# Two of eight squares of attention 1 moved from ScalarE to GpSimd, with new queue orders, in a four-layer kernel

## The chip, the core and the metric

One core of a Trainium2 chip runs the whole kernel. The metric is device time in microseconds.

## The reference, cut to what matters

```python
x = x + _L0_attn_ref(_layernorm(x), ...)   # softmax attention: "a0"
x = x + _L0_ffn_ref(_layernorm(x), ...)    # eight routed experts: "f0"
x = x + _L1_attn_ref(_layernorm(x), ...)   # attention 1: "a1"
x = x + _L1_ffn_ref(_layernorm(x), ...)    # fp4 feed-forward: "f1"
# in _L1_attn_ref, scores of [16 heads, 256, 256] for each sequence
scores = scores - alibi_slopes[None, :, None, None] * jnp.abs(distance)[None, None]
scores = jnp.where(distance[None, None] > 0, jnp.float32(-10000.0), scores)
s = scores / (jnp.abs(scores) + 1.0)
p = ((s + 1.0) * 0.5) ** power[0]
probs = p / (p.sum(axis=-1, keepdims=True) + EPS)
```

x is 32 sequences of 256 tokens with 128 features, in fp32. power is 2.

## The kernel before, in words

A loop body handles six sequences at a time, each in another stage. In body i sequence i+3 is loaded and normalised, i+2 (nn) gets q and k, i+1 (nx) its row maxima, i (a0) runs attention 0, i-1 (f0) the experts, i-2 (a1) attention 1, i-3 (t1) the end of attention 1 and the start of the fp4 layer, i-4 (f1) the rest of that layer. Thirty-two sequences thus make 39 bodies, the first and last ones thinner. Each engine has its own queue, written out by hand in the order of its `body` function, and runs it strictly in that order. Semaphores link the queues.

Attention works on 8 pairs of heads. For pair p of a1, TensorE makes the scores (scores1, lines 503 and 506) in one of two PSUM tiles SC. ScalarE forms abs (a1_abs, line 809), then a logarithm and an exponential that make the reciprocal (a1_rcp, lines 815 and 817). VectorE forms g (g_pair, line 1126), which frees the scores' tile. ScalarE squares g in place (square, line 822), GpSimd masks the square (prob_pair and mask, line 1421), and TensorE multiplies two pairs at a time with V (values, line 543) once both are ready. PT of a1 has four buffers, so g_pair 4 waits for values 0. For a0 ScalarE takes the exponential (exp_pair, line 802) of scores0, which start at line 500.

Around them stand, on TensorE: gates (584), ups (594) and downs (604) of the experts, max_pair (473), f1_gate (611), f1_up (617), f1_turn (629), f1_project (636), route (576), turn_max (488), turn_x (437), turn_out (552), turn_normalised (564), project (570), make_qk and make_v (445 to 457). On VectorE: read_max (1095), hidden (1218), combine (1224), normalise (1135 to 1141), residual, norm (1053), rest (1069), split (1077 and 1080), quant_x and quant_h with ten steps each (957 to 974). On ScalarE: copy_out (826), copies of xT, onT and hT (784, 830, 853), route_exp (839). On GpSimd: weigh (1443), apply_norm (1400 to 1407), add_bias (1415), keep_x2 and keep_x3. SyncE issues the DMAs and is not touched.

## Time and profile before

| | us |
|---|---|
| median of 3 runs | 1988.17 |
| lowest, highest | 1987.51, 1990.83 |
| the profiled execution | 1988.28 |
| its span on the core | 1986.5 |
| TensorE busy (matmuls) | 1625.8 |
| VectorE busy | 1438.9 |
| ScalarE busy | 1385.1 |
| GpSimd busy | 762.5 |

Times within a profile count from the start of its span. One instruction's row gives its start, its length, the engine, the line of the kernel, what it writes and reads, and in square brackets the idle time before it with what ended it. "xN" means that N such instructions are merged in the row. A granted clock of 1.00 is 2.4 GHz and 0.50 is 1.2 GHz.

### The profile page before, as it was taken

The numbers are of one execution on the slowest core, as the hardware profiler recorded it, in microseconds if no ns is written. First come the engines' busy times: TensorE is split into PE (matmuls) and PEld (weight loads), VectorE is DVE, ScalarE is ACT, GpSimd is POOL, SyncE is SP. The second block draws the span as 40 slices with busy tenths as digits, with TensorE's granted clock in tenths as the row PEclk, the third lists the DMA queues.
The fourth block names the chain that finished last, engine by engine and source line by source line (L and its number), as shares of the span: only waits on it lengthen the run. The fifth ranks groups of instructions, "written<-read, shape, count | busy, mean of one in ns | idle before, by whom it ended". The sixth has DMA issues, their size and how long they took to land. (4 is left out here: it accounts for less than half of the span.)

```text
span 1986.5 us, 40320 instructions
## 1 busy us (share of the span) xinstructions
PE 1625.8 (82%) x12813; PEld 978.1 (49%) x12813; DVE 1438.9 (72%) x3615; ACT 1385.1 (70%) x2059; POOL 762.5 (38%) x1008
## 2 busy tenths in 40 slices
PE   0267889898998889888998889889999889888644
PEld 0135455555555555555555555555555555555422
DVE  5545678778778877877778787877877877776644
ACT  1034777777777877777777877877777787777662
POOL 1013344444344344444344434444434443334311
PEclk9978777888878877888888877888888877788766
DMA  2112121222222211222212222122212222111100
GB/s 63 47 35 81 64 63 61 75 76 64 65 68 74 62 64 51 74 74 71 62 64 75 69 64 64 53 74 75 66 62 70 75 64 62 50 49 49 49 27 9
DMA packets 106087, 122.30 MB, mean 62 GB/s; under 512 B 19940, under 2 KB 89220, under 8 KB 101928
## 3 DMA queue, kind: packets, MB, share of 16 engines
q1 hardware_dynamic: 106024, 121.52, 19.6%
q8 instruction: 32, 0.52, 0.1%
q14 instruction: 31, 0.25, 0.0%
HBM read 90.79 MB, written 29.62 MB: 61 GB/s over the span
## 5 line engine op out<-in xcount | busy, mean ns | idle before, releaser
L802 ACT ACTIVATE work<-sc 128x768 f32<-128x768 f32 x256 | 207.5, 811 | 213.1 <-PE sc L506 211.7
L1095 DVE TENSOR_REDUCE mx<-max_scores 128x6 f32<-128x768 f32 x256 | 244.5, 955 | 135.5 <-PE max_scores L479 130.2
L1443 POOL TENSOR_TENSOR work<-work,wts_all 128x512 f32<-128x512 f32 x128 | 221.4, 1740 | 291.2 <-DVE work L1218 277.1
L1421 POOL TENSOR_SCALAR_AFFINE_SELECT work<-work 128x512 f32<-128x512 f32 x256 | 164.2, 647 | 349.8 <-ACT work L822 346.2
L809 ACT ACTIVATE work<-sc,mhalf 128x768 f32<-128x768 f32 x256 | 228.2, 891 | 94.8 <-PE sc L506 92.9
L1126 DVE SCALAR_TENSOR_TENSOR work<-sc,work 128x768 f32<-128x768 f32 x256 | 242.7, 952 | 63.3 <-ACT work L817 38.4
L543 PE MATMUL ot<-work,V_a 128*32 128x256 f32 (+1 forms) x4096 | 256.2, 382 | 0.8 <-POOL work L1421 0.8
L503 PE MATMUL sc<-QS_a,KS_a 64*128 64x256 bf16 x1024 | 160.7, 311 | 113.3 <-DVE work L1126 83.7
L817 ACT ACTIVATE work<-work 128x768 f32<-128x768 f32 x256 | 215.8, 843 | 8.1
L815 ACT ACTIVATE work<-work 128x768 f32<-128x768 f32 x256 | 215.9, 844 | 1.1
L822 ACT ACTIVATE work<-work 128x768 f32<-128x768 f32 x256 | 210.4, 834 | 0.3 <-DVE work L1126 0.2
L1400 POOL TENSOR_SCALAR veps<-mv 128x2 f32<-128x2 f32 x128 | 25.5, 199 | 479.9 <-DVE mv L1057 478.8
L543 PEld LDWEIGHTS ot<-work,V_a 128*32 128x32 f32 x4096 | 120.6, 122 | 115.9 <-issue 76.4
L473 PE MATMUL max_scores<-causal,identb 128*128 128x256 bf16 x512 | 132.5, 353 | 39.9 <-DVE mx L1095 37.0
L503 PEld LDWEIGHTS sc<-QS_a,KS_a 64*128 64x128 bf16 x1024 | 50.4, 95 | 226.8 <-DVE work L1126 124.7
L604 PE MATMUL sc<-Wd,work 128*128 128x128 f32 x1024 | 148.4, 288 | 0.4 <-DVE work L1218 0.4
L594 PE MATMUL sc<-xT,Wu 128*128 128x256 f32 x512 | 141.6, 399 | 1.3 <-ACT work L848 1.0
L604 PEld LDWEIGHTS sc<-Wd,work 128*128 128x128 f32 x1024 | 124.3, 192 | 21.6 <-issue 20.9
L584 PE MATMUL sc<-xT,Wg 128*128 128x256 f32 x512 | 126.5, 392 | 2.1 <-DVE work L1126 2.1
L506 PE MATMUL sc<-QS_a,KS_a 64*128 64x128 bf16 x1024 | 126.0, 243 | 0.0
L1218 DVE TENSOR_TENSOR work<-sc,work 128x512 f32<-128x512 f32 x128 | 87.5, 685 | 47.5 <-PE sc L594 47.5
L1407 POOL TENSOR_SCALAR xh<-x_a,mv,rstd 128x128 f32<-128x128 f32 x128 | 107.1, 842 | 16.1 <-POOL rstd L1402 16.1
(184 smaller groups left out, 3301.8 us busy)
## 6 DMA issues: line engine op xcount, KB each, us to landing
wts_all<-wts_dram SPq DMA_DIRECT2D x32, 1024.0 KB, 4.9
parts_a<-qkp_a SPq DMA_DIRECT2D x128, 192.0 KB, 2.1
QS_a<-parts_a SPq DMA_DIRECT2D x128, 96.0 KB
KS_a<-parts_a SPq DMA_DIRECT2D x128, 96.0 KB
QS_a<-parts_a SPq DMA_DIRECT2D x128, 64.0 KB
KS_a<-parts_a SPq DMA_DIRECT2D x128, 64.0 KB
x_in<-in_x SPq DMA_DIRECT2D x32, 128.0 KB, 2.1
QS_a<-parts_a SPq DMA_DIRECT2D x128, 32.0 KB
```

The costliest lines, as they stand in the source:

```text
L503: mm(o[:, j, 0:T], k[j][:, 0:P], q[j][:], start=not masked, stop=not masked, skip_group_check=True, tile_position=(HALF * j, 0))
L543: last = mm(o[:, 0:cols], V[a][:, t, h, :], src, start=g % 2 == 0 and t == 0, stop=g % 2 == 1 and t == 1, tile_position=(0, c), skip_group ...
L604: last = mm(SC[0][:, t, 0:D], hg[:, e, t * P:(t + 1) * P], Wd[:, e, :], start=e == 0, stop=e == E - 1)
L802: A(PT["a0"][p % RING0][:], SC[1][:, :, 0:BLK], ACT.Exp, scale=DH ** -0.5).then_inc(at["a0", "p_exp"], 1)
L809: A(r, SC[(p + 1) % 2][:, :, 0:BLK], ACT.Abs, bias=mhalf[:, 0:1]).then_inc(s_abs, 1)
L815: A(r, r, ACT.Ln, bias=1.0).then_inc(s_log, 1)
L817: A(r, r, ACT.Exp, scale=-1.0).then_inc(s_rcp, 1)
L822: A(z, z, ACT.Square).then_inc(s_gg, 1)
L1095: V_.tensor_reduce(mx3[:, 2 * p:2 * p + 2, :], MX[:, :, 0:BLK].rearrange("p j (b k) -> p j b k", k=P), AX.X, ALU.max).then_inc(s_max_read, 1)
L1126: V_.scalar_tensor_tensor(PT["a1"][p % RING1][:], SC[(p + 1) % 2][:, :, 0:BLK], 0.5, rcp[p % RRING][:], ALU.max, ALU.mult).then_inc(s_g, 1)
L1421: return G.affine_select(out=z, in_=z, compare_op=ALU.is_ge, fill=fill, base=0, pattern=[[0, 2], [0, 2], [1, P]], channel_multiplier=-1)
L1443: G.tensor_tensor(z, z, wts_all[:, :, 2 * u:2 * u + 2].rearrange("p t e -> p e t"), ALU.mult).then_inc(s_weighed, 1)
```

## The change

Pairs 0, 1, 2, 4, 5 and 6 are still squared by ScalarE (the list ON_ACT). For pairs 3 and 7 GpSimd masks g itself and multiplies it with itself, in two instructions with a semaphore between them. Their masks wait for g instead of for the square. The queues of TensorE, ScalarE, VectorE and GpSimd get other orders inside the same body. The setup step quantise_weights moves to the end of the body before. A function split on GpSimd is added and not called; it is left out below.

```diff
--- before.py
+++ after.py
@@ -45,6 +45,8 @@
 A1_SCALE = 16.0 / DH ** 0.5
 
 G_MASKED = float((np.float32(-10000.0) / np.float32(10001.0) + np.float32(1.0)) * np.float32(0.5))
+
+ON_ACT = (0, 1, 2, 4, 5, 6)
 GG_MASKED = float(np.float32(G_MASKED) * np.float32(G_MASKED))
 
 LEAD, LAG = 3, 4
@@ -224,7 +226,8 @@
         s_rcp = sem("a1_reciprocal_ready")
         s_g = sem("a1_g_ready")
         s_gg = sem("a1_g_squared")
-        s_gm = sem("a1_g_masked")
+        s_gm = sem("a1_square_masked")
+        s_gm1 = sem("a1_g_masked")
         x2_copied = sem("x_f0_kept")
         x3_copied = sem("x_a1_kept")
         s_routed = sem("f0_routed")
@@ -646,38 +649,37 @@
                     turn_x(2, a1, MB)
                 if active(f0):
                     gates(f0, 1)
-                if active(a1):
-                    make_qk("a1", a1, par)
                 if active(nn):
                     turn_x(0, nn, MA)
+                if active(a1):
+                    make_qk("a1", a1, par)
                 if active(a0):
                     scores0(a0, par, 0)
-                if active(f0):
-                    ups(f0, 0)
+                if active(t1):
+                    values("a1", t1, 3)
                 if active(nn):
                     make_qk("a0", nn, par)
-                if active(t1):
-                    values("a1", t1, 3)
                 if isinstance(i, int) and i == -1:
                     turn_fp4_weights()
+                if active(f0):
+                    ups(f0, 0)
+                if active(a1):
+                    make_v("a1", a1, par)
                 if active(a0):
                     scores0(a0, par, 1)
-                if active(a1):
-                    make_v("a1", a1, par)
                 if active(f0):
                     ups(f0, 1)
+                if active(a0):
+                    scores0(a0, par, 2)
                 if active(t1):
                     turn_out("a1", t1)
-                if active(a0):
-                    scores0(a0, par, 2)
                 if active(f0):
                     ups(f0, 2)
                 if active(a0):
                     scores0(a0, par, 3)
+                    values("a0", a0, 0)
                 if active(t1):
                     turn_normalised("a1", t1)
-                if active(a0):
-                    values("a0", a0, 0)
                 if active(f0):
                     ups(f0, 3)
                 if active(a0):
@@ -689,25 +691,25 @@
                     scores0(a0, par, 5)
                 if active(f0):
                     downs(f0, 0)
+                if active(nx):
+                    max_pair(nx, odd, 0)
                 if active(a0):
                     scores0(a0, par, 6)
+                    values("a0", a0, 2)
                 if active(f0):
                     downs(f0, 1)
-                if active(nx):
-                    max_pair(nx, odd, 0)
                 if active(a0):
                     scores0(a0, par, 7)
                 if active(f0):
                     downs(f0, 2)
+                if active(nx):
+                    max_pair(nx, odd, 1)
                 if active(a1):
                     scores1(a1, par, 0)
-                if active(nx):
-                    max_pair(nx, odd, 1)
-                if active(a0):
-                    values("a0", a0, 2)
+                if active(f0):
+                    downs(f0, 3)
+                if active(a0):
                     values("a0", a0, 3)
-                if active(f0):
-                    downs(f0, 3)
                 if active(a1):
                     scores1(a1, par, 1)
                 if active(a0):
@@ -716,17 +718,17 @@
                     scores1(a1, par, 2)
                 if active(a0):
                     turn_normalised("a0", a0)
+                if active(nx):
+                    max_pair(nx, odd, 2)
+                if active(a0):
                     project("a0", a0)
-                if active(nx):
-                    max_pair(nx, odd, 2)
                 if active(a1):
                     scores1(a1, par, 3)
                 if active(nx):
                     make_v("a0", nx, odd)
+                    max_pair(nx, odd, 3)
                 if active(a1):
                     scores1(a1, par, 4)
-                if active(nx):
-                    max_pair(nx, odd, 3)
                 if active(t1):
                     turn_x(3, t1, MB)
                 if active(nx):
@@ -741,22 +743,21 @@
                     values("a1", a1, 0)
                 if active(nx):
                     max_pair(nx, odd, 6)
+                if active(a0):
+                    route(a0)
                 if active(a1):
                     scores1(a1, par, 6)
                 if active(nx):
                     max_pair(nx, odd, 7)
-                if active(a0):
-                    route(a0)
                 if active(a1):
                     scores1(a1, par, 7)
                 if active(f1):
                     f1_turn(f1, 0)
+                    f1_turn(f1, 1)
                 if active(nx):
                     turn_max(nx)
                 if active(a1):
                     values("a1", a1, 1)
-                if active(f1):
-                    f1_turn(f1, 1)
                 if active(t1):
                     f1_gate(t1)
                 if active(f1):
@@ -888,34 +889,33 @@
                     copy_out("a0", a0)
                 if active(a1):
                     a1_abs(a1, 1)
+                    a1_abs(a1, 2)
                     square(a1, 0)
-                    a1_abs(a1, 2)
                 if active(a0):
                     copy_onT("a0", a0)
                 if active(a1):
                     a1_rcp(a1, 1)
                     a1_rcp(a1, 2)
+                    a1_abs(a1, 3)
                     square(a1, 1)
-                    a1_abs(a1, 3)
-                    square(a1, 2)
                     a1_rcp(a1, 3)
                     a1_abs(a1, 4)
                 if active(t1):
                     copy_xT(3, t1, MB)
                 if active(a1):
+                    square(a1, 2)
                     a1_rcp(a1, 4)
                     a1_abs(a1, 5)
                 if active(a0):
                     copy_xT(1, a0, MB)
                 if active(a1):
                     a1_rcp(a1, 5)
+                    square(a1, 4)
                     a1_abs(a1, 6)
-                    square(a1, 3)
                 if active(a0):
                     route_exp(a0)
                 if active(a1):
                     a1_abs(a1, 7)
-                    square(a1, 4)
                 if active(f1):
                     f1_copy_hT(f1, 0)
                 if active(a1):
@@ -934,7 +934,6 @@
                     f1_silu_gate(t1)
                 if active(a1):
                     square(a1, 6)
-                    square(a1, 7)
                 if active(f0):
                     copy_xT(2, f0, MB)
                 if active(a0):
@@ -1262,21 +1261,22 @@
                     f1_quant_h(f1, 2)
                     f1_quant_h(f1, 3)
                     f1_quant_h(f1, 4)
+                if active(a1):
+                    rest("a1", a1)
+                if active(f1):
                     f1_quant_h(f1, 5)
                 if active(a1):
-                    rest("a1", a1)
                     split("a1", a1, 1)
+                if active(f1):
+                    f1_quant_h(f1, 6)
+                if active(a1):
                     split("a1", a1, 2)
                 if active(f1):
-                    f1_quant_h(f1, 6)
+                    f1_quant_h(f1, 7)
                 if active(f0):
                     hidden(f0, 0)
-                if active(f1):
-                    f1_quant_h(f1, 7)
                 if active(a1):
                     copy_v("a1", a1)
-                if isinstance(i, int) and i == -1:
-                    quantise_weights()
                 if active(t1):
                     normalise("a1", t1)
                 if active(f0):
@@ -1290,27 +1290,28 @@
                     residual("a1", t1, odd)
                 if active(nn):
                     rest("a0", nn)
+                if active(t1):
+                    norm(3, t1)
                 if active(f1):
                     f1_quant_h(f1, 9)
-                if active(t1):
-                    norm(3, t1)
                 if active(nx):
                     read_max(nx, 0)
+                    read_max(nx, 1)
+                if active(t1):
+                    f1_quant_x(t1, 0)
+                    f1_quant_x(t1, 1)
                 if active(nn):
                     split("a0", nn, 1)
-                if active(nx):
-                    read_max(nx, 1)
-                if active(t1):
-                    f1_quant_x(t1, 0)
-                    f1_quant_x(t1, 1)
+                if active(t1):
                     f1_quant_x(t1, 2)
+                if active(f0):
+                    combine(f0)
+                if active(t1):
                     f1_quant_x(t1, 3)
-                if active(f0):
-                    combine(f0)
+                if active(a1):
+                    g_pair(a1, 0)
                 if active(t1):
                     f1_quant_x(t1, 4)
-                if active(a1):
-                    g_pair(a1, 0)
                 if active(a0):
                     normalise("a0", a0)
                 if active(t1):
@@ -1332,10 +1333,10 @@
                     read_max(nx, 2)
                 if active(a1):
                     g_pair(a1, 2)
+                if active(t1):
+                    f1_quant_x(t1, 9)
                 if active(a0):
                     norm(1, a0)
-                if active(t1):
-                    f1_quant_x(t1, 9)
                 if active(nx):
                     copy_v("a0", nx)
                     read_max(nx, 3)
@@ -1364,9 +1365,12 @@
                     g_pair(a1, 7)
                 if active(a0):
                     route_weights(a0, 1)
-                    route_weights(a0, 2)
+                if isinstance(i, int) and i == -2:
+                    quantise_weights()
                 if active(f1):
                     f1_residual(f1)
+                if active(a0):
+                    route_weights(a0, 2)
 
             run_bodies(dve, body)
 
@@ -1414,6 +1418,14 @@
                 pool.wait_ge(x_ready[1], count(n - 2))
                 G.tensor_tensor(xb[par][:], X[0][:], bo[:, None, :].to_broadcast([P, TT, D]), ALU.add).then_inc(xb_ready, 1)
 
...
             def mask(z, fill):
 
                 settle(pool)
@@ -1421,17 +1433,28 @@
                 return G.affine_select(out=z, in_=z, compare_op=ALU.is_ge, fill=fill, base=0,
                                        pattern=[[0, 2], [0, 2], [1, P]], channel_multiplier=-1)
 
-            gg_masked = pool.to_reg(GG_MASKED)
+            g_masked, gg_masked = pool.to_reg(G_MASKED), pool.to_reg(GG_MASKED)
 
             def prob_pair(n, p, square):
 
-                pool.wait_ge(s_gg, count(n, PAIRS, p + 1))
                 z = PT["a1"][p % RING1]
+                if p not in ON_ACT:
+                    pool.wait_ge(s_g, count(n, PAIRS, p + 1))
+                    mask(z[:], g_masked).then_inc(s_gm1, 1)
+                    rest = [k for k in range(PAIRS) if k not in ON_ACT]
+                    pool.wait_ge(s_gm1, count(n, len(rest), rest.index(p) + 1))
+                    if square:
+                        ins = G.tensor_tensor(z[:], z[:], z[:], ALU.mult)
+                    else:
+                        ins = G.tensor_tensor(z[:], z[:], pw[:, :, None].to_broadcast([P, 2, BLK]), ALU.pow)
+                    ins.then_inc(at["a1", "p_ready"], 1)
+                    return
+                pool.wait_ge(s_gg, count(n, len(ON_ACT), ON_ACT.index(p) + 1))
                 if square:
                     mask(z[:], gg_masked).then_inc(at["a1", "p_ready"], 1)
                 else:
                     mask(z[:], gg_masked).then_inc(s_gm, 1)
-                    pool.wait_ge(s_gm, count(n, PAIRS, p + 1))
+                    pool.wait_ge(s_gm, count(n, len(ON_ACT), ON_ACT.index(p) + 1))
                     G.tensor_tensor(z[:], z[:], pw_half[:, :, None].to_broadcast([P, 2, BLK]),
                                     ALU.pow).then_inc(at["a1", "p_ready"], 1)
 
@@ -1477,11 +1500,12 @@
                     prob_pair(a1, 0, square)
                 if active(a0):
                     apply_norm(1, a0)
+                if active(a1):
+                    prob_pair(a1, 1, square)
+                    prob_pair(a1, 2, square)
                 if active(nn):
                     add_bias(nn, par)
                 if active(a1):
-                    prob_pair(a1, 1, square)
-                    prob_pair(a1, 2, square)
                     prob_pair(a1, 3, square)
                     prob_pair(a1, 4, square)
                 if active(e3):
```

## Rows read from the trace of the kernel before

**Rows 1.** The page, part 1: busy time, share and instructions of each engine.

```profile
PE 1625.8 (82%) x12813; PEld 978.1 (49%) x12813; DVE 1438.9 (72%) x3615; ACT 1385.1 (70%) x2059; POOL 762.5 (38%) x1008
```

**Rows 2.** Busy time of each engine and granted clock (PEclk) in two stretches.

```profile
core 0: us, PE busy (x) PEld busy (x) DVE busy (x) ACT busy (x) POOL busy (x), PEclk, DMA share, GB/s
942.00:953.00 11.00, 9.86 (x71) 4.25 (x71) 8.70 (x31) 8.85 (x16) 2.99 (x6) 0.50 0.11 34
1110.00:1112.00 2.00, 1.93 (x22) 0.65 (x18) 1.42 (x2) 1.81 (x3) 0.00 (x0) 0.68 0.35 111
```

**Rows 3.** Timeline of TensorE: start us, us, line, operation, count, wait before.

```profile
925.42 0.28 PE L503 MATMUL sc<-QS_a,KS_a 64*128 64x256 bf16 x2
...
925.69 0.39 PE L473 MATMUL max_scores<-causal,identb 128*128 128x256 bf16 x2
...
926.28 1.51 PE L543 MATMUL ot<-work,V_a 128*32 128x256 f32 x32
927.72 1.16 PE L604 MATMUL sc<-Wd,work 128*128 128x128 f32 x8
...
929.67 0.66 PE L552 MATMUL ot<-ident,ots_a 128*128 128x128 f32 x4
...
940.85 0.69 PE L437 MATMUL mm_b<-ident,xh 128*128 128x128 f32 x2 [0.22 <-POOL xh L1407]
...
942.88 1.51 PE L543 MATMUL ot<-work,V_a 128*32 128x256 f32 x16
...
952.95 2.07 PE L611 MATMUL max_scores<-WguT,xT 128*128 128x352 f32 x4 [0.24 <-ACT mT L797]
...
981.63 1.51 PE L543 MATMUL ot<-work,V_a 128*32 128x256 f32 x32
...
1008.30 2.68 PE L611 MATMUL max_scores<-WguT,xT 128*128 128x352 f32 x4 [0.24 <-ACT mT L797]
...
1038.13 1.51 PE L543 MATMUL ot<-work,V_a 128*32 128x256 f32 x32
...
1107.80 0.69 PE L437 MATMUL mm_b<-ident,xh 128*128 128x128 f32 x2 [0.22 <-POOL xh L1407]
...
1109.83 1.51 PE L543 MATMUL ot<-work,V_a 128*32 128x256 f32 x16
...
1119.16 2.52 PE L611 MATMUL max_scores<-WguT,xT 128*128 128x352 f32 x4
```

**Rows 4.** Timeline of VectorE in the same body.

```profile
926.39 0.96 DVE L1095 TENSOR_REDUCE mx<-max_scores 128x6 f32<-128x768 f32 x1 [1.26 <-PE max_scores L479]
...
930.46 0.18 DVE L1135 COPY rden_a<-ot 128x32 f32<-128x32 f32 x1
...
936.91 0.48 DVE L1053 BATCH_NORM_STATS2 stats<-x_a 128x6 f32<-128x128 f32 x2
...
937.71 0.39 DVE L974 TENSOR_TENSOR xh<-qv,qsc 128x256 f32<-128x256 f32 x1
```

**Rows 5.** Timeline of GpSimd in the same body.

```profile
939.22 1.58 POOL L1407 TENSOR_SCALAR xh<-x_a,mv,rstd 128x128 f32<-128x128 f32 x2 [0.24 <-POOL rstd L1402]
```

**Rows 6.** Timeline of ScalarE in the same body.

```profile
925.88 0.90 ACT L809 ACTIVATE work<-sc,mhalf 128x768 f32<-128x768 f32 x1 [0.63 <-PE sc L506]
...
928.43 0.57 ACT L826 COPY ots_a<-ot 128x512 f32<-128x512 f32 x1
...
946.01 0.90 ACT L809 ACTIVATE work<-sc,mhalf 128x768 f32<-128x768 f32 x1 [1.12 <-PE sc L506]
946.81 0.83 ACT L822 ACTIVATE work<-work 128x768 f32<-128x768 f32 x1
...
957.77 1.57 ACT L822 ACTIVATE work<-work 128x768 f32<-128x768 f32 x2
```

**Rows 7.** The weigh product, line 1443: minimum, median, maximum ns.

```profile
L1443 POOL TENSOR_TENSOR work<-work,wts_all x128: 1505/1525/2032, 153.3 to 1861.3; 128x512 f32<-128x512 f32 x128
```

**Rows 8.** The last step of quant_h on VectorE, line 974: minimum, median, maximum.

```profile
L974 DVE TENSOR_TENSOR hq<-qv,qsc x32: 881/2080/2165, 311.0 to 1976.5; 128x704 f32<-128x704 f32 x32
```

More of the change, by code:

```diff
@@ L1292, in body @@
                     rest("a0", nn)
+                if active(t1):
+                    norm(3, t1)
                 if active(f1):
                     f1_quant_h(f1, 9)
-                if active(t1):
-                    norm(3, t1)
                 if active(nx):
                     read_max(nx, 0)
-                if active(nn):
-                    split("a0", nn, 1)
-                if active(nx):
                     read_max(nx, 1)
@@ L1305, in body @@
                     f1_quant_x(t1, 1)
+                if active(nn):
+                    split("a0", nn, 1)
+                if active(t1):
                     f1_quant_x(t1, 2)
-                    f1_quant_x(t1, 3)
                 if active(f0):
@@ L1415, in add_bias, with split @@
                 G.tensor_tensor(xb[par][:], X[0][:], bo[:, None, :].to_broadcast([P, TT, D]), ALU.add).then_inc(xb_ready, 1)
+            def split(a, n):
+                pool.wait_ge(at[a, "rest_ready"], count(n))
+                pool.wait_ge(at[a, "parts_kept"], 16 * count(n - 1, 2))
+                settle(pool)
+                G.tensor_copy(qkp[a][:, 1], qkr[a][:]).then_inc(at[a, "split_step"], 1)
+                pool.wait_ge(at[a, "split_step"], count(n))
+                G.tensor_tensor(qkp[a][:, 2], qkr[a][:], qkp[a][:, 1], ALU.subtract).then_inc(at[a, "parts_ready"], 1)
             def mask(z, fill):
```

19 lines of the change are left out of this document (10 added, 9 removed).

## The prediction

> **What bounds the kernel now.** I first read the busy shares of the page: TensorE 82%, VectorE 72%, ScalarE 70%, GpSimd 38% [rows 1]. No share is near 100%, so the limit changes with the place in the loop body. Next I read TensorE's timeline over one body. From its f1_gate to the end of downs 3 it issues with no gap, mostly at 2.4 GHz (granted clock 1.00). From there to the next f1_gate it has gaps and the clock is 0.50, that is 1.2 GHz, for most of the time [rows 2]. I use three markers on TensorE: the f1_gate (G), values of a0 groups 2 and 3 (V), and values of a1 group 0 (W). G to G is (1119.16 - 952.95) / 3 = 55.40 us [rows 3], and some 30 bodies hold all stages.
>
> G to V is work of TensorE alone. It takes 981.63 - 952.95 = 28.68 us in one body and 1038.13 - 1008.30 = 29.83 us in the next, where the clock stayed low for longer after G: f1_gate itself took 2.68 us there and 2.07 here [rows 3].
>
> V to W, 942.88 - 926.28 = 16.60 us, is a chain through VectorE and ScalarE [rows 3]. Before it ends, VectorE goes from normalise (930.46) to norm 1 (936.91) without idle, GpSimd turns that into xh (939.22), and TensorE waits 0.22 us for it at 940.85, with W three steps later [rows 3, 4, 5].
>
> W to G takes 952.95 - 942.88 = 10.07 us where the clock is 0.50 throughout, and 1119.16 - 1109.83 = 9.33 us where it comes back midway (0.68 over 1110 to 1112) [rows 2, 3]. The mean of the two is 9.70. ScalarE waits 1.12 us for scores 6 there, then squares pair 3 and pair 4 [rows 6]. So two squares lie in this stretch, and only here can a lighter ScalarE shorten the body.
>
> **Part 1, the squares.** ScalarE loses 2 x 0.83 us in each body: pair 3 (946.81) and pair 7, the second of the two squares in the row at 957.77 [rows 6]. Pair 7's square lies beside the gap-free TensorE stretch and is worth nothing. Pair 4's square moves from after abs 7 into the 1.12 us wait before abs 6 [rows 6]. On TensorE route moves ahead of scores 6, and the second f1_turn ahead of turn_max. I walk it at the low clock with the steps of this trace. From the start of W, values 1.44, max 6 1.04, route 0.95, scores 6 0.43, max 7 0.98, scores 7 0.45 and the first f1_turn 0.87 give 6.2. The copy of hT on ScalarE no longer queues behind two squares, so the second f1_turn follows 0.7 later and takes 0.9, turn_max 0.3, values 1.4: 9.4 us instead of 10.07. The walk has one property that the kernel before lacks: from xh of norm 1 to the end of the first f1_turn, some 8 us, TensorE has no gap.
>
> In the body with the better clock, TensorE had been without a gap from 1107.80 to about 1111.4 when it rose [rows 2, 3]. I therefore expect the clock to rise inside the 8 us in nearly every body. Route, max 7, scores 7 and the turn then cost about half, until ScalarE's abs 7, hT and two logarithm-exponential pairs bound the rest: 8.4 to 8.9 us, so I take 8.65, which is 1.05 less than 9.70. The Trainium skill (TensorE: Matmul & The Clock Gate, What's actually happening) says that the gate sets the rate by how busy the engine has recently been. By that rule the longer gap-free run helps, and without it the sum would have 9.4 here; the trace agrees in the two bodies compared.
>
> **Part 2, the order ahead of W.** Values 2 (half of the 1.44 us from 926.28 to 927.72) and max 1 (926.28 - 925.69 = 0.59) now stand ahead of scores1 0, so it starts 1.3 us later, 1.2 after a present wait of 0.1 for the last exp. abs 0, log, exp and copy_out follow it as a chain on ScalarE: (928.43 - 925.88) + 0.58 = 3.13 us [rows 6]. copy_out thus ends at 927.1 + 3.1 = 930.2, turn_out moves from 929.67 to 930.3, and normalise from 930.46 to 931.05 [rows 3, 4]. From there VectorE is full to norm 1, and the last step of quant_x (0.3) now comes first: norm 1 at 931.05 + 6.45 + 0.3 = 937.8 instead of 936.91, so W comes 0.9 later [rows 4, 5]. Moving downs 3 ahead of values 3 would hide combine, but the read of max 1 (now 926.75 instead of 926.39) and five small steps of VectorE stand ahead of combine, which stays at 928.9.
>
> **Part 3, the order from G to V.** TensorE's set of work is the same and it has no gap, so I cost the moves of turn_x 0, make_qk, values 3 of t1, ups, make_v and max 0 at nothing. The cover is the waits of ScalarE for scores in this stretch. One is used up, by an estimate: values 3 of t1 and make_v now stand ahead of scores0 1, which comes 0.5 us later, and scores0 2 then waits about 0.15 for its exp. The bounds are 0 and the 0.5. The moves of rest, split and quant_h give VectorE 0.5 us of idle and delay hidden 0 by about a microsecond; ups 2 is not due before that. In the two bodies above the clock rose after G. If in half of the bodies it is up at G already, G to V is nearer to 28.3 than to 29.2 there, a mean gain of 0.45 [rows 3].
>
> **Part 4, GpSimd.** It gets two multiplications of 128 x 768. No row has that shape; the nearest, of 128 x 512, takes 1525 ns at the median [rows 7], so by size 2.3 us. The longest of 128 x 512 took 2032 ns, so the bounds are 1.5 and 3.0 us [rows 7]. Pair 3's product ends about 3 us after W and is first needed 7 us after it. Pair 7's ends about 8.6 us after G and values 3 of t1 comes at 10.9. Both are hidden; what is queued behind them (mask 4, keep_x3) is due later still.
>
> VectorE and GpSimd can hold each other up: quant_h's last step takes 881 ns at the least but 2080 at the median, where it starts beside a weigh product, and the weigh products themselves range from 1505 to 2032 ns [rows 7, 8]. The Trainium skill (SBUF — State Buffer, Who interferes with whom) says that a VectorE instruction with two SBUF inputs and a GpSimd instruction that reads SBUF lock each other out for the whole instruction. By that rule the product of pair 7 could hold quant_h's product with qinv for up to 2.3 us; the trace agrees in the two spreads named. In the walk this step starts at G + 10.7, after the product has ended, so nothing is added.
>
> quantise_weights moves from the start of body -1 to the end of body -2, with no active VectorE step between the two places: nothing. The spread of the weights starts some 0.5 us later after f1_residual and is not late.
>
> **The sum.** Per body +0.90 (W later) + 0.15 (exp) - 1.05 (W to G) - 0.45 (clock after G) = -0.45 us; times 28 is -13. Two drain bodies with little TensorE work, where ScalarE is full, give another -2. The profiled execution took 1988.28 us (span 1986.5 and 1.8 around it), 0.1 above the median of 1988.17, so the forecast is 1988 - 14 = 1974 us.
>
> **Rivals.** (a) The clock stays low between W and G. Then the terms are +0.90 + 0.15 - 0.30, with nothing gained after G: +0.7 us per body, 20 in all, 2007 us. It decides where the granted clock is 0.50 from W to G in most bodies. For it speaks that in body 952.95 4.5 us without a gap, from 940.85 on, brought no rise [rows 2, 3]. (b) The products come too late: if pair 7's starts later than G + 8.4, it holds quant_h and then rest and make_v of a1. A microsecond per body less the gain is +0.55, 2003 us. Against it stands a slack of two microseconds. (c) ScalarE bounds more than I see and the whole 1.66 us comes back in 30 bodies: -50 us, 1938. Against it stand its waits for TensorE. (d) The head's loss and the tail's gain cancel, or the split hides as before: 1988.
>
> **Chances.** Forecast 0.47, (a) 0.25, (b) 0.08, (c) 0.08, (d) 0.12. A measurement of this kernel can tell about 0.2% (4 us) from no change. Faster: 0.47 + 0.08 = 0.55; same 0.12; slower 0.25 + 0.08 = 0.33. The range takes in (a) and (b) with their spread and most of the way to (c): with W to G at 8.0, G to V at 28.3 in all bodies and W only 0.5 later, each body gains 1.5 us, 1946. So 1946 to 2010; the faster cases alone span 1946 to 1984.
>
> **What would show it.** Right: G to W 0.6 us longer than the 45.8 of now (29.2 and 16.6); a granted clock of 1.00 somewhere between W and G in most bodies; W to G 8.4 to 8.9 us; squares 3 and 7 gone from ScalarE and no wait of TensorE on a GpSimd product. Wrong: W to G of 9.4 at clock 0.50, TensorE waits on the products, or quant_h steps of over 2 us at G + 10.7. The weakest step is the clock, then the place of scores1 0.

## The result, and the profile after

| | before | after |
|---|---|---|
| median, us | 1989.55 | 1995.09 |
| lowest, highest | 1987.24, 1993.21 | 1992.49, 1998.43 |
| the profiled execution | 1988.28 | 1994.5 |
| TensorE busy | 1625.8 | 1604.0 |
| VectorE busy | 1438.9 | 1420.4 |
| ScalarE busy | 1385.1 | 1343.3 |
| GpSimd busy | 762.5 | 842.6 |

The kernels ran in turn, eight times each. The ratio of after to before is 1.0029, with a 95% interval of 1.0018 to 1.0040: the change makes the kernel 0.3% slower. The forecast was 1974 us, 14 us faster. The time lies in its range of 1946 to 2010 us, and the sign is wrong.

This is the busy part of the page of after; it answers to [rows 1].

```profile
PE 1604.0 (80%) x12813; PEld 986.2 (49%) x12813; DVE 1420.4 (71%) x3615; ACT 1343.3 (67%) x1995; POOL 842.6 (42%) x1072
```

Every engine but GpSimd is busy for less time, and the span is longer, so the loss is in waits or in the order. I measured the bodies of both traces between the markers G and W of the prediction, with the start of downs 0 and of a0's project (line 573 in after) as two more. V can't serve here, since values 2 and 3 no longer stand side by side in after. These are the means over the steady bodies, in us; which bodies are taken as the first and the last moves a mean by up to 0.05:

| stretch | before | after | change |
|---|---|---|---|
| G to downs 0 | 23.44 | 22.97 | -0.47 |
| downs 0 to project | 11.95 | 12.60 | +0.65 |
| project to W | 10.35 | 10.91 | +0.56 |
| W to G | 9.72 | 9.23 | -0.49 |
| body | 55.46 | 55.71 | +0.25 |

Twenty-eight bodies at +0.25 make 7 us; the medians differ by 5.5. The two profiled executions differ by 6.2 us of span: 2.0 come before the first f1_gate of a full body (288.61 and 290.63), 6.6 in the 25 bodies behind it, and the last bodies give 2.4 back.

**W to G.** TensorE's timeline of after, from the xT of norm 1 through W (949.16) to the next G (958.39):

```profile
947.13 0.69 PE L440 MATMUL mm_b<-ident,xh 128*128 128x128 f32 x2 [0.69 <-POOL xh L1411]
...
949.16 1.51 PE L546 MATMUL ot<-work,V_a 128*32 128x256 f32 x16
...
951.57 1.02 PE L579 MATMUL mm_b<-Wr,xT 128*128 128x8 f32 x4
952.52 0.40 PE L506 MATMUL sc<-QS_a,KS_a 64*128 64x256 bf16 x2
...
954.28 0.88 PE L632 MATMUL mm_b<-ident,hq 128*128 128x128 f32 x3
955.77 0.90 PE L632 MATMUL mm_b<-ident,hq 128*128 128x128 f32 x3 [0.62 <-ACT hqT L855]
956.61 0.41 PE L491 MATMUL max_scores<-identb,mparts 128*48 128x128 bf16 x2
```

No row between 947.13 and the first f1_turn (954.28) has a wait in brackets, so the gap-free run of 8 us that I had walked is there. The granted clock over it is the next thing to read. The windows of the same stretch (columns: us, then the busy time of TensorE, of its weight loads, VectorE, ScalarE and GpSimd with their instructions, the granted clock, the share of the DMA engines, GB/s):

```profile
947.00:950.00 3.00, 2.87 (x20) 1.08 (x24) 1.17 (x2) 2.67 (x5) 2.92 (x6) 0.50 0.32 105
950.00:953.00 3.00, 3.00 (x27) 1.57 (x20) 2.49 (x4) 1.89 (x3) 1.37 (x2) 0.50 0.15 44
953.00:958.00 5.00, 4.38 (x32) 2.18 (x34) 4.03 (x21) 4.67 (x9) 0.37 (x1) 0.50 0.00 0
958.00:961.00 3.00, 3.00 (x24) 2.03 (x14) 2.90 (x9) 2.95 (x8) 2.27 (x4) 0.76 0.03 8
```

The clock stays at 0.50, 1.2 GHz, right through and rises only behind G. W to G takes 9.23 us in every steady body, and the clock is 0.50 from W to G in all of them. Before, W to G took 9.3 us in the bodies where the clock came back midway and 10.07 where it did not [rows 3]. After is thus shorter than both, at the low clock alone.

**Downs 0 to W.** The head of the chain, on TensorE of after:

```profile
931.18 0.38 PE L476 MATMUL max_scores<-causal,identb 128*128 128x256 bf16 x2
931.50 0.23 PE L479 MATMUL max_scores<-KS_a,QS_a 48*128 48x128 bf16 x2
931.56 0.27 PE L482 MATMUL max_scores<-KS_a,QS_a 48*128 48x256 bf16 x2
931.67 0.28 PE L506 MATMUL sc<-QS_a,KS_a 64*128 64x256 bf16 x2
...
935.30 0.66 PE L555 MATMUL ot<-ident,ots_a 128*128 128x128 f32 x4 [0.72 <-ACT ots_a L827]
...
937.20 0.44 PE L567 MATMUL mm_b<-ident,on_a 128*128 128x128 f32 x2 [0.94 <-DVE on_a L1140]
...
940.98 0.28 PE L506 MATMUL sc<-QS_a,KS_a 64*128 64x256 bf16 x2 [2.02 <-DVE work L1125]
...
944.53 0.69 PE L440 MATMUL mm_b<-ident,xh 128*128 128x128 f32 x2 [1.32 <-DVE V_a L1087]
```

Scores1 0 (931.67) stands behind max 1, as the order says. Its chain on ScalarE ends in the wait of 0.72 us of turn_out, and normalise makes TensorE wait 0.94 more. Next, VectorE ahead of norm 1, and GpSimd beside it:

```profile
942.57 0.71 DVE L973 TENSOR_TENSOR xh<-qv,qsc 128x256 f32<-128x256 f32 x1
943.20 0.47 DVE L1052 BATCH_NORM_STATS2 stats<-x_a 128x6 f32<-128x128 f32 x2
```

```profile
942.35 0.65 POOL L1433 TENSOR_SCALAR_AFFINE_SELECT work<-work 128x512 f32<-128x512 f32 x1
944.28 0.19 POOL L1404 TENSOR_SCALAR veps<-mv 128x2 f32<-128x2 f32 x1 [1.28 <-DVE mv L1056]
```

The last step of quant_x (942.57) stands ahead of norm 1 (943.20) and takes 0.71 us. It starts while GpSimd's mask of pair 0 (942.35 to 943.00) runs. The summary of this step over all its occurrences (least, median and most, in ns) is, in before and then in after:

```profile
L974 DVE TENSOR_TENSOR xh<-qv,qsc x32: 390/393/424, 273.8 to 1960.1; 128x256 f32<-128x256 f32 x32
```

```profile
L973 DVE TENSOR_TENSOR xh<-qv,qsc x32: 411/709/718, 275.8 to 1967.2; 128x256 f32<-128x256 f32 x32
```

The same instruction on the same data went from 393 to 709 ns, and now it lies on the path. The Trainium skill (SBUF — State Buffer, Who interferes with whom) has the rule that a VectorE instruction with two SBUF inputs contends with a GpSimd instruction that reads SBUF, and that the contention is an exclusive lock. The trace agrees that the two hold each other up: the mask of 0.65 us had run for 0.22 when the step began, and of the 0.43 us that it still ran the step lost 0.32.

**G to downs 0** became 0.47 us shorter, with the clock rising behind G as before. These are ups 2 and its neighbours, in before and then in after:

```profile
914.12 0.22 PE L506 MATMUL sc<-QS_a,KS_a 64*128 64x128 bf16 x2
914.27 1.13 PE L594 MATMUL sc<-xT,Wu 128*128 128x256 f32 x4
915.25 0.39 PE L500 MATMUL sc<-causalT,identb 128*128 128x256 bf16 x2
```

```profile
919.17 0.66 PE L555 MATMUL ot<-ident,ots_a 128*128 128x128 f32 x4
919.66 1.03 PE L597 MATMUL sc<-xT,Wu 128*128 128x256 f32 x4
920.53 0.38 PE L503 MATMUL sc<-causalT,identb 128*128 128x256 bf16 x2
```

Ups behind bf16 scores holds TensorE for 915.25 - 914.27 = 0.98 us, and behind the fp32 turn_out for 920.53 - 919.66 = 0.87, with a granted clock of 1.00 in both. Fp32 work follows bf16 work five times between G and downs 0, in before as in after, so the number of changes is the same. What differs is the work that stands behind them: three of the four ups before, one of the four after. Values of 16 matmuls hold TensorE for 0.79 us behind either kind.

**The products.** GpSimd's product of 128 x 768 in one body, and over all bodies (least, median and most, in ns):

```profile
949.63 1.47 POOL L1447 TENSOR_TENSOR work<-work 128x768 f32<-128x768 f32 x1
```

```profile
L1447 POOL TENSOR_TENSOR work<-work x64: 1465/1466/1478, 228.0 to 1950.3; 128x768 f32<-128x768 f32 x64
```

It is 1.47 us, where I had estimated 2.3. No engine waits for a product in the steady bodies; in the whole trace TensorE waits for one once, 1.9 us.

### The profile page after: what moved, and what is told of

The parts are those of the page before. It is cut to its first block and busy times, and to the rows that moved or that the text cites. A ratio compares the mean times of both kernels' runs of the same rounds, so it can differ in the third digit from the quotient of the medians.

```text
span 1992.7 us, 40369 instructions
## 1 busy us (share of the span) xinstructions
PE 1604.0 (80%) x12813; PEld 986.2 (49%) x12813; DVE 1420.4 (71%) x3615; ACT 1343.3 (67%) x1995; POOL 842.6 (42%) x1072
## 5 line engine op out<-in xcount | busy, mean ns | idle before, releaser
L1466 POOL TENSOR_TENSOR work<-work,wts_all 128x512 f32<-128x512 f32 x128 | 207.6, 1632 | 289.3 <-DVE work L1217 281.6
L1404 POOL TENSOR_SCALAR veps<-mv 128x2 f32<-128x2 f32 x128 | 40.8, 319 | 612.8 <-DVE mv L1056 610.2
L546 PE MATMUL ot<-work,V_a 128*32 128x256 f32 (+1 forms) x4096 | 262.8, 383 | 2.3 <-POOL work L1447 1.9
L818 ACT ACTIVATE work<-work 128x768 f32<-128x768 f32 x256 | 215.8, 843 | 8.1
L816 ACT ACTIVATE work<-work 128x768 f32<-128x768 f32 x256 | 215.5, 842 | 1.1
L823 ACT ACTIVATE work<-work 128x768 f32<-128x768 f32 x192 | 161.3, 840 | 20.3 <-DVE work L1125 20.3
L597 PE MATMUL sc<-xT,Wu 128*128 128x256 f32 x512 | 135.7, 388 | 1.3 <-DVE work L1217 1.3
L785 ACT COPY xT<-mm_b 128x256 f32<-128x256 f32 x96 | 35.1, 366 | 122.4 <-PE mm_b L440 122.4
L1411 POOL TENSOR_SCALAR xh<-x_a,mv,rstd 128x128 f32<-128x128 f32 x128 | 100.9, 795 | 15.8 <-POOL rstd L1406 15.8
```

The lines of the kernel that those rows point to most:

```text
L546: last = mm(o[:, 0:cols], V[a][:, t, h, :], src, start=g % 2 == 0 and t == 0, stop=g % 2 == 1 and t == 1, tile_position=(0, c), skip_group ...
L816: A(r, r, ACT.Ln, bias=1.0).then_inc(s_log, 1)
L818: A(r, r, ACT.Exp, scale=-1.0).then_inc(s_rcp, 1)
L823: A(z, z, ACT.Square).then_inc(s_gg, 1)
L1466: G.tensor_tensor(z, z, wts_all[:, :, 2 * u:2 * u + 2].rearrange("p t e -> p e t"), ALU.mult).then_inc(s_weighed, 1)
```

## The experiments

The theory after the result: the split costs nothing, W to G gains 0.5 us, and the order between downs 0 and W takes more than that back, by two moves, values 2 and max 1 ahead of scores1 0 (the head), and the last step of quant_x ahead of norm 1. The rivals: the split itself costs, by GpSimd's two products beside VectorE; or the loss comes from the order ahead of downs 0; or any order gives the same body, since the clock sets it. All ratios are to the kernel before, run in turn on the same chip, with a 95% interval. The kernel before had a median of 1991.8 to 1992.2 us beside these runs and of 1989.55 beside after; so a difference between a median below and that of after understates the gain by some 2 us; the ratios don't.

**order_only: the queues of after, with all eight squares on ScalarE.**

```diff
-ON_ACT = (0, 1, 2, 4, 5, 6)
+ON_ACT = (0, 1, 2, 3, 4, 5, 6, 7)
@@ ScalarE
+                    square(a1, 3)
                     square(a1, 4)
                     a1_abs(a1, 6)
@@
                     square(a1, 6)
+                    square(a1, 7)
```

> The new queue orders alone: all eight squares are back on ScalarE (pair 3 just ahead of pair 4, pair 7 behind pair 6), GpSimd only masks. Theory A (the orders ahead of values of a1 group 0 cost 0.7 us per body, and the tail of the body gives back 0.5): 1995 to 2000 us, and group 0 starts 46.4 us after f1_gate as in the changed kernel, a little more behind it for pair 3's square. Theory B (the products on GpSimd, by lateness or by holding VectorE up, cost what is lost): 1988 to 1991 us, as the kernel before.

It took 1998.91 us, 1.0035 (1.0022 to 1.0049), in the same cycle of bodies as after: 55.60, 55.12 and 56.53 us, W to G 9.23. The orders alone carry the whole loss. They also carry the whole gain of W to G, with both squares on ScalarE.

**split_only: the queues of before, with squares 3 and 7 taken from ScalarE and given to GpSimd.**

```diff
@@ before, ScalarE
                     a1_abs(a1, 6)
-                    square(a1, 3)
@@
                     square(a1, 6)
-                    square(a1, 7)
... (GpSimd's prob_pair as in the change)
```

> The split alone: pairs 3 and 7 masked and multiplied by GpSimd, all queues in the order of the kernel before. Theory A: ScalarE waits for scores right behind square 3, and square 7 lies beside full TensorE work, so 1985 to 1990 us, no change that can be measured. Theory B: 1993 to 1997 us, the whole loss of the change.

It took 1987.77 us, 0.9978 (0.9969 to 0.9987). Two ScalarE instructions fewer per body, 53 us of ScalarE in all (64 x 0.83), bring 4 us: W to G is still 10.08 us in some bodies and 9.2 in others. The split does no harm: of the 53 us at most 4 or 5 come back.

**norm_first: after, with the last step of quant_x behind norm 1 again.**

```diff
-                if active(t1):
-                    f1_quant_x(t1, 9)
                 if active(a0):
                     norm(1, a0)
+                if active(t1):
+                    f1_quant_x(t1, 9)
```

> The changed kernel with one swap back on VectorE: norm 1 ahead of the last step of quant_x. That step takes 0.71 us there, as it starts beside a mask on GpSimd, instead of 0.39. If norm 1 to xh to group 0 is the chain, as theory A has it, group 0 comes 0.6 us earlier: 1995 less 28 x 0.6, 1976 to 1984 us. If instead the copy of v or the scores bound that stretch, 1993 to 1997 us.

It took 1969.07 us, 0.9888 (0.9873 to 0.9903), 26 us less than after and below what I expected. The step's summary:

```profile
L973 DVE TENSOR_TENSOR xh<-qv,qsc x32: 391/394/425, 274.8 to 1940.9; 128x256 f32<-128x256 f32 x32
```

It is back at 394 ns. G to W went from 46.5 to 45.38, and that is more than the step: downs 0 to W lost 0.6 us, and G to downs 0 lost 0.5 more. The first bodies take up to 55.3 us, and from the eighth on the length settles at 54.61.

**old_head: after, with TensorE's order from downs 0 to scores1 1 as before.**

```diff
@@ after, TensorE (max 0 behind downs 1 again; not shown)
...
-                    values("a0", a0, 2)
...
-                    max_pair(nx, odd, 1)
                 if active(a1):
                     scores1(a1, par, 0)
-                if active(f0):
-                    downs(f0, 3)
+                if active(nx):
+                    max_pair(nx, odd, 1)
                 if active(a0):
+                    values("a0", a0, 2)
                     values("a0", a0, 3)
+                if active(f0):
+                    downs(f0, 3)
```

> The changed kernel with TensorE's order between downs 0 and downs 3 as in the kernel before, so scores1 0 starts 1.2 us earlier and combine comes 0.5 us later. Theory A: normalise comes earlier by 0.4 to 0.6 us and group 0 with it, 1980 to 1988 us. Rival: the VectorE chain ahead of combine is as long as ever and sets the pace, 1993 to 1997 us.

It took 1966.76 us, 0.9874 (0.9859 to 0.9889), although the step of quant_x is as long as in after:

```profile
L973 DVE TENSOR_TENSOR xh<-qv,qsc x32: 415/722/732, 272.2 to 1937.4; 128x256 f32<-128x256 f32 x32
```

Again the body is 54.61 us, G to W 45.39 and G to downs 0 22.36. So either of the two moves, taken back, turns the loss into a gain of over 1%, and the two gains are larger than the two moves: 1.1 us per body each, where downs 0 to W lost 0.6 and 0.5.

**both: norm_first and old_head together**, the two diffs above in one kernel, which should show whether they add up.

> The changed kernel with both repairs at once: norm 1 ahead of the last step of quant_x, and TensorE's order from downs 0 to downs 3 of the kernel before. Each alone brought the body from 55.7 to 54.6 us. If the chain to group 0 alone sets the body, the two add up at least in part: 53.8 to 54.3 us per body, 1945 to 1960 us. If something else holds the body at 54.6 us (the moment at which the clock rises after f1_gate was the same in both), 1964 to 1970 us.

It took 1962.6 us, 0.9853 (0.9838 to 0.9868): 26 and 28 us taken apart, 32 together. The further gain is not one of the steady body: of the 6.3 us by which this span is shorter than that of norm_first, 4.9 lie ahead of the f1_gate at 831.56, in the bodies that come before the length settles. The steady body is still 54.61 us on average (54.57 and 54.65 in turn), but its parts differ: G to downs 0 takes 23.5 us, 1.0 more than in norm_first; G to W 45.88; W to G 8.7. Windows from W (932.08) to G (940.77), with the columns of above:

```profile
932.00:936.00 4.00, 3.65 (x38) 1.70 (x36) 3.30 (x4) 3.71 (x6) 2.28 (x3) 0.76 0.21 66
936.00:940.00 4.00, 2.86 (x24) 1.44 (x24) 3.73 (x20) 3.63 (x9) 0.30 (x1) 0.67 0.00 0
940.00:944.00 4.00, 4.00 (x20) 2.43 (x13) 3.71 (x13) 3.95 (x8) 3.06 (x5) 0.50 0.02 6
```

Here is the clock that I had forecast: up between W and G, and W to G at 8.7 us, inside my 8.4 to 8.9. It gave the body nothing. The clock was back at 0.50 at G, the f1_gate took 2.71 us where it took 2.09 in norm_first, and the 1.0 us more behind G took back the 0.5 us of W to G and the 0.5 us that came between downs 0 and W.

```profile
940.77 2.71 PE L614 MATMUL max_scores<-WguT,xT 128*128 128x352 f32 x4
```

**norm_first_all_act: norm_first with all eight squares on ScalarE.**

> norm_first with all eight squares on ScalarE: what the split is worth in a good order. If ScalarE is not the bound there either, 1969 to 1973 us, the time of norm_first and a little for the last body. If the lighter ScalarE is what the order lives on, 1990 us or more.

It took 1972.25 us, 0.9901 (0.9885 to 0.9916), with the same body of 54.61 us. Here the split is worth 3 us. Since the steady bodies are equal, these come from the first and the last bodies.

**tail_only: before, with the split and only the new order from W to G.**

```diff
@@ before, TensorE
+                if active(a0):
+                    route(a0)
                 if active(a1):
                     scores1(a1, par, 6)
                 if active(nx):
                     max_pair(nx, odd, 7)
-                if active(a0):
-                    route(a0)
@@
                     f1_turn(f1, 0)
+                    f1_turn(f1, 1)
... (turn_max and values 1 stay)
-                    f1_turn(f1, 1)
@@ ScalarE
                     a1_rcp(a1, 5)
+                    square(a1, 4)
                     a1_abs(a1, 6)
-                    square(a1, 3)
...
                     a1_abs(a1, 7)
-                    square(a1, 4)
@@
-                    square(a1, 7)
... (GpSimd's prob_pair as in the change)
```

> The kernel before with the split and only the tail's order of the change: route ahead of scores 6, both f1_turns together, square 4 ahead of abs 6. Theory: the part from group 0 to f1_gate falls from a mean of 9.7 to 9.2 us at the low clock, nothing is lost ahead of it: 0.4 us per body, 1974 to 1980 us. If the gain needs the other moves too, 1985 to 1990.

It took 1966.02 us, 0.987 (0.9855 to 0.9885), with the body at 54.61 us and W to G at 9.23. This part of the change, with the split, is worth 1.3%. W to G gives 0.49 us of the 0.85 per body. The rest is G to downs 0, 23.08 instead of 23.44, in which nothing was moved: f1_gate, at the low clock for its first part, takes 2.32 us in every steady body, where it took 2.07 to 2.68 before. I read that as the clock rising sooner behind G on average.

**tail_only_all_act: the same, with all eight squares on ScalarE.**

> tail_only with all eight squares on ScalarE (pair 3 just ahead of pair 4), so the kernel before with only route, the second f1_turn and square 4 moved. If the gain of tail_only is the order's, 1966 to 1971 us. If the lighter ScalarE carries it, 1985 to 1992 us.

It took 1969.12 us, 0.9883 (0.9865 to 0.9901), body 54.61 us. The gain is that of the tail's order, in which square 3 now stands ahead of abs 6 beside square 4; the split is worth 3 us of it, again outside the steady bodies.

**old_tail: after, with the three moves of tail_only taken back** (route, the second f1_turn and square 4; the split stays).

> The changed kernel with the tail's order of the kernel before: route behind scores 6 and max 7, the second f1_turn behind values 1, square 4 behind abs 7. Theory: the tail gives back about 0.5 us per body in the changed kernel, so 2005 to 2012 us, and group 0 to f1_gate takes 9.7 us or more. Rival: a spell of the higher clock returns in some bodies and makes up for it, 1993 to 1999 us.

It took 2012.42 us, 1.01 (1.0082 to 1.0118). W to G is 10.08 us in 21 of 24 bodies and 9.2 in the other three, where the clock rose midway; in six more it rose only just ahead of G. The bodies are 55.3 to 57.5 us long, 56.5 on average. So the rival's spell of the higher clock returned in a few bodies and did not make up for the rest. Against after (W to G 9.23) the tail's order is worth 0.74 us of W to G per body and, by the ratios, 0.7% or some 14 us in all. The rest of the change costs 1% on its own. The profiled execution took 2019.38 us, the longest of the four, so its bodies may be somewhat longer than those of the median. One of the six bodies with the clock up at G begins like this:

```profile
1081.03 1.42 PE L614 MATMUL max_scores<-WguT,xT 128*128 128x352 f32 x4 [0.34 <-ACT mT L799]
1082.98 1.60 PE L639 MATMUL mm_b<-WdT,hqT 128*128 128x128 f32 x12 [0.53 <-ACT hqT L856]
```

F1_gate takes 1.42 us at the full rate, and then TensorE waits 0.53 for ScalarE's copy hqT. G to downs 0 is 22.63 us there, the same as in the body at 1024.78, whose f1_gate takes 1.95 as the clock rises behind G.

**filled: norm_first, with max_pair 2's matmuls repeated** once in the wait ahead of a0's turn_out and once ahead of turn_normalised, and twice behind project, so that TensorE has fewer gaps ahead of W. They write the same values again. The question was whether the clock then stays up to G.

```diff
+                if active(nx):
+                    fill(nx, odd, 2, 1)
                 if active(a0):
                     turn_out("a0", a0)
...
+                if active(nx):
+                    fill(nx, odd, 2, 1)
                 if active(a0):
                     turn_normalised("a0", a0)
+                    project("a0", a0)
                 if active(nx):
+                    fill(nx, odd, 2, 2)
                     max_pair(nx, odd, 2)
-                if active(a0):
-                    project("a0", a0)
```

> norm_first with TensorE's waits between combine and scores1 3 filled with repetitions of the matmuls of max_pair 2 (one before turn_out, one before turn_normalised, two after project), which write the same values again; max_pair 2 itself comes after project. If the clock stays at 2.4 GHz through the stretch after them, group 0 to f1_gate falls to 8.4 us or less and the time to 1935 to 1955 us. If the clock falls all the same, 1968 to 1980 us, the fillings costing a little.

It took 1978.85 us, 0.993 (0.9916 to 0.9943). The granted clock over the filled stretch and then over the next, in which W to G lies:

```profile
930.00:940.00 10.00, 7.20 (x68) 3.56 (x64) 9.19 (x26) 9.65 (x15) 3.86 (x7) 1.00 0.22 66
941.00:953.00 12.00, 10.79 (x80) 4.86 (x79) 8.74 (x28) 10.75 (x18) 5.52 (x8) 0.50 0.16 46
```

The same stretch of norm_first has TensorE busy for less of it, at a lower clock:

```profile
922.50:932.50 10.00, 5.20 (x42) 2.83 (x40) 9.23 (x26) 9.65 (x15) 3.90 (x7) 0.87 0.20 64
```

So the filling keeps the clock at 1.00 until 940, and it falls all the same ahead of W. W to G is 9.23 us and the steady body 54.61, as without the filling. The stretch ahead of W is no shorter for the higher clock, as VectorE and ScalarE set it. The 10 us that the filling costs lie outside the steady bodies, 7.5 of them before the first of those that I measured.

**norm_first_extra: norm_first, with max_pair 0 writing its causal part twice,** some 0.3 us more work for TensorE in the gap-free stretch, between downs 0 and W.

```diff
-                for j in range(2):
+                for j in (0, 1, 0, 1)[0:4 if p == 0 else 2]:
```

> norm_first with 0.3 us more work of TensorE in each body: max_pair 0 writes its causal part twice, inside the stretch from f1_gate to the end of downs 3 in which TensorE has no gap. If the work of the queues sets the body of 54.61 us, it becomes 54.9 and the time rises from 1969 to about 1978 us. If the moment of the clock's rise holds the body at 54.61 us, as the equal bodies of norm_first, old_head, tail_only and filled suggest, the body stays and the time is 1968 to 1972 us.

It took 1972.06 us, 0.99 (0.9882 to 0.9918). The body stays 54.61 us. These are three f1_gates in a row of norm_first, and two of norm_first_extra:

```profile
891.09 2.09 PE L614 MATMUL max_scores<-WguT,xT 128*128 128x352 f32 x4
...
945.71 2.09 PE L614 MATMUL max_scores<-WguT,xT 128*128 128x352 f32 x4
...
1000.32 2.09 PE L614 MATMUL max_scores<-WguT,xT 128*128 128x352 f32 x4
```

```profile
949.61 1.86 PE L614 MATMUL max_scores<-WguT,xT 128*128 128x352 f32 x4
...
1004.22 1.87 PE L614 MATMUL max_scores<-WguT,xT 128*128 128x352 f32 x4
```

Both are 54.61 us apart, and the f1_gate of the second is 0.22 us shorter: the clock rose earlier in it. The first half microseconds with a clock above 0.50 are, in norm_first and in norm_first_extra:

```profile
1001.50:1002.00 0.50, 0.50 (x3) 0.24 (x2) 0.50 (x1) 0.50 (x2) 0.34 (x1) 0.86 0.05 13
```

```profile
1005.00:1005.50 0.50, 0.50 (x3) 0.39 (x2) 0.47 (x3) 0.50 (x4) 0.32 (x1) 0.91 0.08 23
```

If each window holds one step from 0.50 to 1.00, the means of 0.86 and 0.91 put the rise at 1001.64 and 1005.09, an estimate, so 1.32 us behind G in the first and 0.87 in the second. Work that runs at twice the rate for 0.45 us longer is done 0.22 us sooner. Downs 0 to W grew by 0.22 us, which is the added work as measured, and G to downs 0 shrank by 0.22 (22.50 to 22.28). So the earlier rise gave back what the work had cost, and I read these bodies as held by the moment of the rise and not by the amount of work. That is a reading and one test of it; what fixes the moment no run shows.

**both_all_act: both, with all eight squares on ScalarE.**

> both with all eight squares on ScalarE: what the split is worth in the fastest kernel so far, whose bodies have a spell at 2.4 GHz between group 0 and f1_gate, so that ScalarE is the tighter engine there. If the split is worth something anywhere it is here: 1968 to 1980 us against 1963. If not, 1963 to 1967.

It took 1962.3 us, 0.9851 (0.9834 to 0.9869). In the best order the split is worth nothing.

## Why the prediction was wrong

The sum was +0.90 + 0.15 - 1.05 - 0.45 = -0.45 us per body; measured were +0.25. Term by term:

- **W to G, -1.05: this step failed.** Its words were "I therefore expect the clock to rise inside the 8 us in nearly every body". The 8 us without a gap came, and the clock was 0.50 through them in every body. The walk at the low clock, 9.4 us, was good (9.23), and -0.49 instead of -1.05 is an error of 0.56 us, most of the 0.70 by which the sum missed. I had one body with a rise midway and one without, and made a rule of the first. My own rows spoke against it: the body with the rise had been gap-free for 3.6 us (1107.80 to 1111.4) and the one without for 4.5 (from 940.85), which I named under rival (a) only. The Trainium skill (TensorE: Matmul & The Clock Gate, What's actually happening), which ties the rate to recent activity, was read with that same rule; 8 us of busy TensorE at 0.50 do not bear out my use of it. I had also tied this step to the lighter ScalarE, by the copy of hT that no longer queues behind two squares. W to G is 9.23 us in order_only and in tail_only_all_act too, with all squares on ScalarE, so the moves bring it and not the split.
- **The worth of that step was wrong too.** In both the clock did rise between W and G and W to G came to 8.7 us; the body did not get shorter, since G to downs 0 then took 1.0 us more. I had treated the two stretches as independent, and even added a gain in the second to that in the first.
- **W later, +0.90: too small.** Downs 0 to W grew from 22.30 to 23.51, by 1.21. The order of the steps was right: scores1 0, copy_out, turn_out, normalise, norm 1. The head's part was well sized, +0.65 up to project against 0.6. What I missed is the size of the last step of quant_x, 0.3 in my sum and 0.63 from its start to that of norm 1 in the trace (0.71 long), as the mask of pair 0 ran beside it. I had looked up the lock between VectorE and GpSimd for the new products and not for a step that only moved. I also put no wait of turn_x 3 into the walk; it now waits 1.32 us for copy_v (944.53), beside the same chain, so it adds nothing of its own.
- **G to V, +0.15 - 0.45 = -0.30: G to downs 0 gave -0.47, for another reason.** The clock was not up at G in any steady body of after, as I had wanted for half of them. The orders of TensorE that I had costed at nothing brought it. In a body of before and one of norm_first whose f1_gates are alike (2.07 and 2.09 us, at 952.95 and 945.71), G to downs 0 takes 22.98 and 22.50, so the order alone is worth nearly all of it. Fewer ups behind bf16 work is the difference that the rows show, at 0.11 us for each of two; the rest is spread over smaller steps. The -0.45 for a clock up at G was doubtful besides: in old_tail such bodies have no shorter G to downs 0 than others (22.63 us), as TensorE waits for hqT instead. The +0.15 for a wait on exp did not come: no row of TensorE between the f1_gate at 902.78 and downs 0 at 925.65 has a wait in brackets.
- **GpSimd, nothing: right.** The product took 1.47 us instead of 2.3, nothing waited for it in the steady bodies, and split_only shows that the split by itself costs nothing. **ScalarE, nothing outside the tail: right**; the split is worth 0 to 4 us wherever it was tried alone or taken back, so rival (c), 50 us, is far off.

Rival (a), that the clock stays low between W and G, is what happened. I gave it +0.7 us per body and 2007 us; its mechanism was right and its price too high. W to G gained 0.49 instead of 0.30 and G to downs 0 gained 0.47, where I had put +0.15, and against that W came 1.21 later instead of 0.90. Rival (d), at 1988 us the nearest in number, had the head's loss and the tail's gain cancel. They nearly did: the tail's order gains 1.2% alone (tail_only_all_act) and the rest of the change costs 1.0% (old_tail). That the time lies in the range is no merit of the sum, whose sign was wrong. The prediction named as weakest the clock and then the place of scores1 0. Both were weak: the first did not come, and old_head gained 28 us by taking the second back.

What stays open: which work of TensorE between W and G would let the clock rise there. The stretch was gap-free in after and the clock was low; in both it rose. The same order also gives different moments: three bodies of after in a row have f1_gates of 2.46, 1.96 and 2.71 us (902.78, 958.39 and 1013.50) as the clock rises sooner or later behind G, and their lengths of 55.60, 55.12 and 56.53 us come again and again in turn. And that norm_first, old_head and tail_only end at the same 54.61 us by different ways is measured, while the tie to the moment of the rise was tested by one run only, norm_first_extra.

The experiments give a kernel better than before and after: both, at 0.9853, or both_all_act, the same without the split, at 0.9851.

## What to carry to other kernels

A queue order and a split that come in one change are to be costed and measured apart: here the order of the tail was worth 1.2%, the order ahead of W took it back, and the split, which gave the change its name, was worth at most some 0.2%. A step that is moved ahead of the critical one is to be costed at its length beside its new neighbours, on GpSimd too, and not at the length that it had in its old place. And where a stretch runs at a clock that changes, a saving is only a saving if the stretch behind it starts in the same state; forecasts that add gains from either side of such a point may add gains that exclude each other.

## What the runs showed of the hardware that I had not expected

- Nine kernels with different work or orders had steady bodies of 54.61 us (norm_first, old_head, tail_only, filled, norm_first_extra, both on average, and the three whose names end in all_act, both_all_act on average), and 0.22 us of added matmuls cost the body nothing.
- TensorE was busy for 8 us without a gap at a granted clock of 0.50, and, in filled, had 1.00 over 10 us of which it was busy for 7.20. A busy TensorE and a high clock are not the same thing in this kernel.
- A GpSimd product of 128 x 768 of a tile with itself takes 1.47 us, less than the weigh product of 128 x 512 with 1.53 at the median [rows 7].
- Ups takes 0.98 us behind bf16 matmuls and 0.87 behind fp32 ones, at the same clock of 1.00. Values of 16 matmuls take 0.79 behind either.
